# Fetching 2 of every 128 row columns row by row from two hardware queues in a spectral convolution with sampled attention

## The chip, the cores and the metric

The kernel runs on one core of a Trainium2 chip. The metric is device microseconds for one execution. Engine names are those of the profile: PE is TensorE's matmuls, PEld its weight loads, DVE is VectorE, ACT is ScalarE, POOL is GpSimd, SP is SyncE. SPq and ACTq mark DMA instructions that SP's and ACT's sequencers issue themselves.

## The reference

The input is x, 8 images of 64 channels and 256x256 pixels, in float32. The first layer adds to x a spectral convolution of its group norm: a DCT over both axes, 32x32 low and 32x32 high modes mixed over the channels by two weight tensors, and the DCT back. The second layer works on the group norm of that sum:

```
Q, K, V = 1x1 convolutions (64 -> 64 channels); off = 1x1 convolution of Q (64 -> 2*4)
rx = clip(gx + off[:, r, 0], 0, W-1).astype(int32)      # r = 0..3
ry = clip(gy + off[:, r, 1], 0, H-1).astype(int32)
Kg, Vg = K, V at pixel (ry, rx)                          # 4 sampled pixels for each pixel
attn = sigmoid(sum_c(Q * Kg) / 8)
out  = sum_r(attn * Vg)
x    = x + out
```

So each pixel takes four rows of K and V from pixels that are known only at run time: 8 * 65536 * 4 rows of 128 floats (512 bytes).

## The kernel before, in words

**Tiling.** A group is 512 pixels (two image rows), laid out as 128 partitions by J = 4 pixels. With R = 4 samples a group has NG = 16 row columns: in one column each of the 128 partitions takes one row of 512 bytes. There are 128 groups in an image and 1024 in all. `slots` walks them in turns of TURN = 8 slots, unrolled; a slot is one group, u is its place in the turn.

**Two images at once.** While the attention of image b runs over its 128 groups, the first layer of image b+1 is prepared in the same slots, in four stages of 32 slots (4 turns): stage a, row DCT (`rowdct`, `keep_rowdct`); stage b, column DCT and mixing of modes (`stage_b`); stage c, DCT back and the sum x1 (`stage_c`); stage d, K and V rows of the next image, stored to a table in HBM (`kv`, `keep_kv`). Before the loop over images the first image is prepared alone, and beside the last image's attention nothing is prepared.

**One slot, engine by engine.** Every engine has its own hand-written order, and an engine executes it strictly in that order; semaphores tie the engines. In slot G:
- PE: `front(G+1)` (query and offsets, four matmuls), `finish(G-2)` (transposes of the result), then the stage's matmuls.
- DVE: `front(G+1)` (eight small operations from offsets to row indices `idx`), the stage's part, `finish(G-2)`, `attend(G-1)`: it waits for the gathered rows, then product (L794), sum to scores (L798), after ACT's sigmoid the weighted product (L800), and the sum (L803).
- ACT: `front(G+1)` (copies the query out of PSUM, `qs`), the stage's copies, `attend(G-1)` (query back to PSUM, `ps_a<-qs`; sigmoid of the scores, L976).
- POOL: `gather(G)`, 16 indirect DMAs (L430), one for each column, into one of RR = 4 row buffers. It waits for `idx` of the group and for the attention of group G-4 (`pv_done`), which frees the buffer.
- SP: `store_and_load` (stores group G-4, loads group G+2) and the stage's loads.

In stage b the order on PE is column DCT of slot s, which waits for ACT's copies `T1s` of slot s, then a transpose, then the mixing of slot s-1 (32 small matmuls, L485); ACT's `keep_mixed` waits for that mixing before ACT goes on to `attend`. In stage c ACT's copies `Vs` start PE's `columns` and `planes` in the same way, and DVE's `add_planes` waits for them. In stage d ACT copies four groups of K and V (`kvs`), PE being at most two ahead of it, and stores them.

Of the kernel before, what the change touches and what calls it, by code (L numbers as in the profile page):

```python
# [34 lines left out]
I32 = mybir.dt.int32  # L35
# [5 lines left out]
P = 128  # L41
# [3 lines left out]
R = 4  # L45
# [11 lines left out]
KV = 2 * C  # L57
QO = C + 2 * R


# [6 lines left out]
C_GY = C_GX + NG  # L67
C_GM = C_GY + GROUPS + 1
C_END = C_GM + P


def shape_constants():
# [24 lines left out]
    t[:, C_GX:C_GX + NG] = np.repeat(px % W, R, axis=1)  # L97
    s = np.arange(GROUPS + 1) % GROUPS
    t[:, C_GY:C_GY + GROUPS + 1] = (GP // W) * s[None, :] + (J * p // W)[:, None]
    c = np.arange(C)  # L100
# [30 lines left out]
def uses(s, u, ring):  # L131

    return (s - u) // TURN * (TURN // ring) + u // ring + 1


# [22 lines left out]
def spectral_conv_and_sampled_attention(nc, x, w1, w2, Wq, bq, Wk, bk, Wv, bv, Wo, bo, consts, out):  # L158
    ctx = ExitStack()
    with ctx:  # L160
# [42 lines left out]
        above = sb("above", [P, 2, NG])  # L203
        rows = sb("rows", [P, RR, NG, KV])
        prod = sb("prod", [P, NG, C])
# [9 lines left out]
        ofs = sb("ofs", [C, 2, MODES])  # L215
        V = sb("V", [MODES, C, 2, MODES])
        Vs = sb("Vs", [2 * MODES, 2, KH])
        x1o = sb("x1o", [P, 2, 2, GP])
        xd = sb("xd", [C + 1, 2, 4, GP])
        kvs = sb("kvs", [P, 2, 4, J * KV])  # L220
        Us = kvs[:, 0, 0:2, 0:W]
# [19 lines left out]
        ps_y = bank("ps_y")  # L241
        ps_m = bank("ps_m")
        ps_a = bank("ps_a")
        ps_b = [bank(f"ps_b{i}") for i in range(3)]
# [14 lines left out]
        idx_ready = sem("idx_ready")  # L259
        gathered = [sems(f"gathered{u}_", 2) for u in range(RR)]  # L260
        prod_done = sem("prod_done")
# [43 lines left out]
        def lead(eng):  # L305

            eng.wait_ge(consts_loaded, 16)

        block = ctx.enter_context(nc.Block())


        @block.sync
        def _(sp):
# [35 lines left out]
            def load_x1(G, u):  # L351
# [3 lines left out]
                             ).then_inc(xg_loaded[u], 16)  # L355

            def store_out(G, u):
                ready = value(sp, G + 1)
                lead(sp)
                sp.wait_ge(out_ready, ready)  # L360
                b, s = G >> GROUP_BITS, G & (GROUPS - 1)
                if not isinstance(G, int):
                    b = b.with_bounds(max_val=B - 1)
                sp.dma_start(out_v[bass.ds(b, 1), :, bass.ds(s, 1), :].rearrange("b c s f -> c (b s f)"),
                             xg[0:C, u, :]).then_inc(out_stored[u], 16)

            def store_and_load(G, u, load=True):
                if not isinstance(G, int) or G >= 4:
                    store_out(G - 4, (u - 4) % TURN)
                if load:  # L370
                    load_x1(G + 2, (u + 2) % TURN)


# [3 lines left out]
            x1_complete(0)  # L377
            load_x1(0, 0)
            load_x1(1, 1)
            slots(sp, lambda s, u: load_groups(0, s, u), first=True)  # L380

            def batch(b, par):
                n = b + 1
                G0 = GROUPS * b
                if isinstance(b, int) and b == B - 1:
                    def slot(s, u):
                        store_and_load(G0 + s, u, load=not (isinstance(s, int) and s >= GROUPS - 2))
                    slots(sp, slot, last=True, count=GROUPS)
                    return

                def slot_a(s, u):
                    store_and_load(G0 + s, u)
                    load_planes(n, s, u, 0)

                def slot_b(s, u):
                    store_and_load(G0 + SEG + s, u)
                    load_mixing(n, s, u)

                def slot_c(s, u):
                    store_and_load(G0 + 2 * SEG + s, u)  # L400
                    load_planes(n, s, u, 1)

                def slot_d(s, u):
# [3 lines left out]
                    load_groups(n, s, u)  # L407

                slots(sp, slot_a, first=isinstance(b, int) and b == 0)
# [12 lines left out]
        def _(pool):  # L422
            def gather(G, u, par):
# [4 lines left out]
                at_least(pool, pv_done, used)  # L428
                for k in range(NG):
                    nc.gpsimd.indirect_dma_start(  # L430
                        out=rows[:, u % RR, k, :], out_offset=None, in_=tab[par],
                        in_offset=bass.IndirectOffsetOnAxis(ap=idx[:, u % RR, k:k + 1], axis=0),
                    ).then_inc(gathered[u % RR][k * 2 // NG], 16)

            def batch(b, par):

                stored = value(pool, 16 * (SEG // 2) * (b + 1))
                lead(pool)
                for k in range(2):
                    pool.wait_ge(kv_stored[k], stored)  # L440
                slots(pool, lambda s, u: gather(GROUPS * b + s, u, par),
# [6 lines left out]
        def _(pe):  # L448
# [113 lines left out]
            def front(G, u, par):  # L562
# [20 lines left out]
            pe.wait_ge(weights_loaded, 16 * 8)  # L583
            pe.wait_ge(memsets_done, 10)
            for i in range(3):
# [72 lines left out]
        def _(dve):  # L658
            v_ = nc.vector
            v_.memset(ones[:, :], 1.0).then_inc(memsets_done, 1)  # L660
            v_.memset(xg[C:C + 1, :, :], 1.0).then_inc(memsets_done, 1)
            v_.memset(xd[C:C + 1, :, :, :], 1.0).then_inc(memsets_done, 1)
            v_.memset(norm[C:C + 1, 0:C], 0.0).then_inc(memsets_done, 1)
            v_.memset(norm[C:C + 1, C:C + 1], 1.0).then_inc(memsets_done, 1)
# [4 lines left out]
            v_.memset(Vs[:, :, :], 0.0).then_inc(memsets_done, 1)  # L669
            dve.wait_ge(memsets_done, 10)  # L670
            dve.wait_ge(consts_loaded, 16)
# [90 lines left out]
            def front(G, s, u):  # L762
# [22 lines left out]
                v_.scalar_tensor_tensor(out=idx[:, u % RR, :], in0=posr[:, 1, :], scalar=float(W), in1=posr[:, 0, :],  # L785
                                        op0=ALU.mult, op1=ALU.add).then_inc(idx_ready, 1)

            def attend(G, u):
                v = u % RR
                for k in range(2):  # L790
                    dve.wait_ge(gathered[v][k], 16 * (NG // 2) * uses(G, u, RR))
                dve.wait_ge(q_staged, G + 1)
# [76 lines left out]
        def _(act):  # L869
# [38 lines left out]
            def stage_channels(n, s, u):  # L908
                k = SEG * n + s
                act.wait_ge(memsets_done, 10)  # L910
                at_least(act, u_ready, k)
# [52 lines left out]
            def front(G, u):  # L964
                act.wait_ge(qo_ready, G + 1)
                act.wait_ge(pos_step, 7 * G + 2)
                at_least(act, q_staged, G - RR + 1)
                copy(qs[:, u % RR, :].rearrange("p (j c) -> p j c", j=J),
# [29 lines left out]
            def batch(b, par):  # L998
# [4 lines left out]
                def main(G, u, prepare=None, has_next=True):  # L1003
# [4 lines left out]
                    if not isinstance(G, int) or G >= 1:  # L1008
                        attend(G - 1, (u - 1) % TURN)

                if isinstance(b, int) and b == B - 1:
                    slots(act, lambda s, u: main(G0 + s, u, None, not (isinstance(s, int) and s == GROUPS - 1)),
# [51 lines left out]
```

## Time and profile before

| what | value |
|---|---|
| three runs | 21237.75, 21275.8, 21277.65 us (median 21275.8) |
| the profiled execution's own time | 21239.17 us |
| its span | 21237.4 us |
| busy: POOL, DVE, PE, ACT | 15463.8, 9322.9, 8676.1, 2224.4 us |
| indirect DMAs of POOL | 16384 |
| first group's gather starts | 768.4 us |

The span is the profiled execution from its first to its last instruction; the profile's views describe that one execution. Busy time leaves out what the sequencers themselves do: registers, branches, semaphores and issuing DMAs. "Idle before <- X" in a row is how long the engine stood still before that instruction, and X what ended it.

### The profile page before, as it was taken

The numbers are of one execution on the slowest core, as the hardware profiler recorded it, in microseconds if no ns is written. First come the engines' busy times: TensorE is split into PE (matmuls) and PEld (weight loads), VectorE is DVE, ScalarE is ACT, GpSimd is POOL, SyncE is SP. The second block draws the span as 40 slices with busy tenths as digits, with TensorE's granted clock in tenths as the row PEclk, the third lists the DMA queues.
The fourth block names the chain that finished last, engine by engine and source line by source line (L and its number), as shares of the span: only waits on it lengthen the run. The fifth ranks groups of instructions, "written<-read, shape, count | busy, mean of one in ns | idle before, by whom it ended". The sixth has DMA issues, their size and how long they took to land.

```text
span 21237.4 us, 180338 instructions
## 1 busy us (share of the span) xinstructions
PE 8676.1 (41%) x46214; PEld 7904.3 (37%) x46214; DVE 9322.9 (44%) x15602; ACT 2224.4 (10%) x6515; POOL 15463.8 (73%) x16388
## 2 busy tenths in 40 slices
PE   8635353443534434353443534435353443511111
PEld 8634253442534334243343524335243342411111
DVE  2244544445444444444444454444544445433433
ACT  1100010001100011000110001100011000100000
POOL 0477777777777777777777777777777777777777
PEclk9555555555555555555555555555555555555555
DMA  6445453444535444354443534445453454522222
GB/s 162 147 104 114 117 145 106 109 115 124 143 96 115 114 127 140 92 118 115 133 129 97 119 114 137 120 103 114 118 142 110 106 115 120 146 76 66 65 66 63
DMA packets 2122777, 2422.53 MB, mean 114 GB/s; under 512 B 1368592, under 2 KB 1368592, under 8 KB 2122384
## 3 DMA queue, kind: packets, MB, share of 16 engines
q0 software_dynamic: 524288, 1074.79, 20.1%
q1 hardware_dynamic: 1426064, 940.34, 18.9%
q10 hardware_dynamic: 172032, 402.69, 5.0%
q8 instruction: 182, 2.98, 0.1%
q14 instruction: 211, 1.73, 0.0%
HBM read 1879.67 MB, written 536.87 MB: 114 GB/s over the span
## 4 chain that ended last, share of the span: by engine, by line
POOL 72%; issue 23%; PE 3%; POOLq 1%; DVE 1%; DMA 0%; ACT 0%; SPq 0%; DVEq 0%; ACTq 0%
POOL rows L430 72%; PE ps_b L540 1%; PE ps_b L485 1%; PE ps_b L463 1%; POOLq L148 0%; DMA rows<-kv_rows,idx 0%; POOLq L155 0%; PE ps_b L523 0%; DVE prod L794 0%; DVE score L798 0%; DVE prod L800 0%; DMA x<-x1o 0%; PE ps_b L472 0%; DVE x1o L702 0%; ACT T1s L871 0%
## 5 line engine op out<-in xcount | busy, mean ns | idle before, releaser
L430 POOL DMA_INDIRECT rows<-kv_rows,idx x16384 | 15463.6, 944 | 5760.7 <-issue 4990.9
L578 PE MATMUL ps_y<-cst,ysum 128*64 128x128 f32 x4096 | 1058.1, 414 | 12215.0 <-issue 6992.4
L794 DVE TENSOR_TENSOR prod<-rows,ps_a 128x1024 f32<-128x1024 f32 x1024 | 1250.4, 1221 | 9915.7 <-DMA rows<-kv_rows,idx 6858.8
L578 PEld LDWEIGHTS ps_y<-cst,ysum 128*64 128x64 f32 x4096 | 551.0, 158 | 12462.5 <-issue 12387.5
L568 PE MATMUL ps_qo<-wqo,xg 65*128 65x72 f32 x8192 | 2118.2, 437 | 12.5 <-ACT wqo L871 7.2
L568 PEld LDWEIGHTS ps_qo<-wqo,xg 65*128 65x128 f32 x8192 | 2002.5, 328 | 169.7 <-issue 158.7
L540 PE MATMUL ps_b<-wkv,xd 65*128 65x128 f32 x8192 | 1953.5, 440 | 1.1 <-DMA xd<-x 1.1
L803 DVE TENSOR_REDUCE ysum<-prod 128x256 f32<-128x1024 f32 x1024 | 1929.9, 1885 | 35.0
L540 PEld LDWEIGHTS ps_b<-wkv,xd 65*128 65x128 f32 x8192 | 1934.4, 330 | 9.5 <-DMA xd<-x 1.3
L485 PE MATMUL ps_b<-xds,wm 128*64 128x2 f32 x16384 | 1843.8, 249 | 0.1
L485 PEld LDWEIGHTS ps_b<-xds,wm 128*64 128x64 f32 x16384 | 1822.9, 203 | 49.5 <-issue 49.5
L800 DVE TENSOR_TENSOR prod<-rows,ps_a 128x1024 f32<-128x1024 f32 x1024 | 1250.8, 1221 | 259.4 <-ACT ps_a L976 259.4
L976 ACT ACTIVATE ps_a<-score 128x16 f32<-128x16 f32 x1024 | 191.9, 187 | 10356.9 <-DVE score L798 10356.9
L798 DVE TENSOR_REDUCE score<-prod 128x16 f32<-128x1024 f32 x1024 | 1249.1, 1220 | 35.0
L809 DVE TENSOR_TENSOR xg<-ps_y,xg 64x512 f32<-64x512 f32 x1024 | 1087.0, 1062 | 61.4 <-DVE bn L675 50.0
L463 PEld LDWEIGHTS ps_b<-cst,xa 128*128 128x128 f32 x4096 | 901.3, 333 | 18.0 <-issue 9.8
L871 ACT ACTIVATE kvs<-ps_b 128x512 f32<-128x512 f32 (+1 forms) x1280 | 709.8, 554 | 1876.1 <-PE ps_b L540 1494.6
L463 PE MATMUL ps_b<-cst,xa 128*128 128x64 f32 x4096 | 896.8, 415 | 9.9 <-DMA xa<-in_x 9.9
L871 ACT ACTIVATE qs<-ps_qo 128x256 f32<-128x256 f32 x1024 | 393.4, 384 | 3471.8 <-DVE pos L771 3433.2
L702 DVE TENSOR_TENSOR x1o<-ps_b,xa 128x512 f32<-128x512 f32 x512 | 329.6, 685 | 556.5 <-PE ps_b L523 553.2
L523 PE MATMUL ps_b<-kvs,cst 64*128 64x256 f32 x2048 | 541.3, 643 | 7.1 <-DVE x1o L702 6.7
L523 PEld LDWEIGHTS ps_b<-kvs,cst 64*128 64x128 f32 x2048 | 430.0, 322 | 71.9 <-DVE x1o L702 18.1
(75 smaller groups left out, 4450.5 us busy)
## 6 DMA issues: line engine op xcount, KB each, us to landing
xa<-in_x SPq DMA_DIRECT2D x512, 512.0 KB, 4.1
wm<-in_L_conv_weights SPq DMA_DIRECT2D x256, 1024.0 KB
kv_rows<-kvs ACTq DMA_DIRECT2D x256, 1024.0 KB
rows<-kv_rows,idx POOLq DMA_INDIRECT x16384
x<-x1o ACTq DMA_DIRECT2D x256, 512.0 KB, 2.8
xg<-x SPq DMA_DIRECT2D x1024, 128.0 KB, 3.1
xd<-x SPq DMA_DIRECT2D x256, 512.0 KB, 5.4
out_x<-xg SPq DMA_DIRECT2D x1024, 128.0 KB
```

The lines of the kernel that those rows point to most:

```text
L430: nc.gpsimd.indirect_dma_start(out=rows[:, u % RR, k, :], out_offset=None, in_=tab[par], in_offset=bass.IndirectOffsetOnAxis(ap=idx[:, u % ...
L463: last = mm_(T[:, v, i, :], xa[:, u % RP, i, a:a + P], Dr[:, j, :], start=(j == 0), stop=(j == 1))
L485: last = mm_(ps_b[1][0:C, 2 * kw:2 * kw + 2], wm[:, u // 2 % 2, :, MODES * (u % 2) + kw], xds[:, u % 2, kw, :], start=True, stop=True)
L540: last = mm_(ps_b[i % 2][:, KV * j:KV * (j + 1)], px[:, j, :], wkv[:, :], start=True, stop=True)
L568: last = mm_(ps_qo[u % 2][:, QO * j:QO * (j + 1)], px[:, j, :], wqo[:, par, :], start=True, stop=True)
L578: last = nc.tensor.transpose(ps_y[0:C, P * j:P * (j + 1)], ysum[:, j, :], ident)
L794: v_.tensor_tensor(prod[:, :, :].rearrange("p (j r) c -> p j r c", j=J), rows[:, v, :, 0:C].rearrange("p (j r) c -> p j r c", j=J), q_px, ...
L798: v_.tensor_reduce(score[:, :], prod[:, :, :], axis=AX.X, op=ALU.add).then_inc(score_ready, 1)
L800: v_.tensor_tensor(pv[:, :, :], rows[:, v, :, C:KV], attn.unsqueeze(2).broadcast_to([P, NG, C]), op=ALU.mult).then_inc(pv_done, 1)
L803: v_.tensor_reduce(ysum[:, :, :], pv[:, :, :].rearrange("p (j r) c -> p j c r", j=J), axis=AX.X, op=ALU.add)\
L809: v_.tensor_tensor(x1_px, ps_y[0:C, :].rearrange("c (j p) -> c j p", j=J), x1_px, op=ALU.add)\
L871: return nc.scalar.activation(o, i, ACT.Copy)
```

## The change: two columns of each turn by other queues

In the last group of a turn (u = 7, LAST) POOL issues 14 indirect DMAs, not 16. The last two columns (both of the pixel column j = 3, samples 2 and 3) are taken by SP and ACT, one column each, as 128 DMAs of one row: 1 partition, 512 bytes, at an address in a register. For that the indices of these two columns must be known a turn earlier: SP loads x1 of group LAST a second time (`xe`, `load_early`), PE makes its offsets beside group u = 0 (`off_early`), DVE turns them to indices (`early_front`, eight small operations), PE transposes them to 2 partitions beside group u = 1, and ACT copies them to `idxt`. In each of the slots u = 1 to 7, SP and ACT then load 18 or 19 of these indices from SBUF to registers and issue as many DMAs (`take_rows`). Group LAST has a row buffer of its own, the fifth, so that its rows may land over the whole turn. To make room in SBUF, V now lies in the memory of xd, which is not in use at that time. `table_complete`, which POOL had alone, is now also waited for by SP and ACT at the start of an image.

```diff
+LAST = TURN - 1
+HELPED = NG - 2
+SPREAD = TURN - 1
...
+def buffer_of(u):
+    return RR if u == LAST else u % RR
...
+def cut(i):
+    return P * i // SPREAD
...
+        def take_rows(eng, engine, which, landed, G, u, par):
+            if u == 0:
+                return
+            ready, used = value(eng, (G - u) // TURN + 1), value(eng, G - u)
+            lead(eng)
+            eng.wait_ge(idxt_ready, ready)
+            at_least(eng, pv_done, used)
+            _, picked = nc.values_load_multi_w_load_instructions(
+                idxt[which:which + 1, cut(u - 1):cut(u)], engines=[engine], min_val=0, max_val=H * W - 1,
+                skip_runtime_bounds_check_because="the positions are clamped to the image")
+            for k, pixel in enumerate(picked):
+                p = cut(u - 1) + k
+                eng.dma_start(rows[p:p + 1, RR, HELPED + which, :], tab[par][bass.ds(pixel, 1), :]).then_inc(landed, 16)
...
@@ sync
                 if load:
                     load_x1(G + 2, (u + 2) % TURN)
+                    if (u + 2) % TURN == 0:
+                        load_early(G + 2)
...
                 def slot_a(s, u):
                     store_and_load(G0 + s, u)
                     load_planes(n, s, u, 0)
+                    help_gather(G0 + s, u)
@@ gpsimd
-                for k in range(NG):
+                v = buffer_of(u)
+                for k in range(HELPED if u == LAST else NG):
@@ tensor, front
+                if u == 0:
+                    loaded = value(pe, 2 * G + 16)
+                    lead(pe)
+                    pe.wait_ge(xe_loaded, loaded)
+                    last = mm_(off_early, xe[:, :].rearrange("c (p j) -> c j p", j=J)[:, EARLY, :], wqo[:, par, C:QO],
+                               start=True, stop=True)
+                if u == 1:
+                    ready = value(pe, (G - 1) // TURN + 1)
+                    lead(pe)
+                    pe.wait_ge(idxe_ready, ready)
+                    last = nc.tensor.transpose(idx_early, idxe[:, :], ident)
@@ vector, front
+                if u == 0:
+                    early_front(G, s)
@@ vector, attend
+                if u == LAST:
+                    dve.wait_ge(rows_from_sp, 16 * P * ((G - LAST) // TURN + 1))
+                    dve.wait_ge(rows_from_act, 16 * P * ((G - LAST) // TURN + 1))
@@ scalar, front
+                if u == 1:
+                    at_least(act, rows_from_sp, 16 * P * ((G - 1) // TURN))
+                    at_least(act, rows_from_act, 16 * P * ((G - 1) // TURN))
+                    copy(idxt[:, :], idx_early).then_inc(idxt_ready, 1)
@@ scalar, main
                     if not isinstance(G, int) or G >= 1:
                         attend(G - 1, (u - 1) % TURN)
+                    take_rows(act, mybir.EngineType.Activation, 1, rows_from_act, G, u, par)
```

What moves on the engines. POOL, the first turn of the first image (L430 before, L510 after is the indirect DMA; the rest is the loop's control): before,

```order
L421 UNCONDITIONAL_BRANCH
L430 DMA rows<-kv_rows,idx 128x128 x128
L123 UNCONDITIONAL_BRANCH
L123 ISA
L430 DMA rows<-kv_rows,idx 128x128 x16
```

and after the change:

```order
L500 UNCONDITIONAL_BRANCH
L510 DMA rows<-kv_rows,idx 128x128 x126
L127 UNCONDITIONAL_BRANCH
L127 ISA
L510 DMA rows<-kv_rows,idx 128x128 x16
```

Of the 128 indirect DMAs of a turn 126 are left. ACT, one slot of stage b (T1s, V and ofs are the stage's copies, `ps_a<-score` is the sigmoid; V is called xd in the change): before,

```order
L976 ACTIVATE ps_a<-score 128x16 [waits score_ready]
L871 ACTIVATE qs<-ps_qo 128x256 [waits q_staged,pos_step,qo_ready]
L871 ACTIVATE T1s<-T 128x2x64 [waits coldct_done]
L871 ACTIVATE T1s<-T 128x2x64
L871 ACTIVATE V<-ps_b 32x2x64 [waits of_transposed]
L871 ACTIVATE ofs<-ps_b 64x64 [waits of_transposed,mixed]
L871 ACTIVATE ps_a<-qs 128x256 [waits pv_done,q_copied]
```

and after the change, the 18 pairs of ISA and DMA cut to one:

```order
L1099 ACTIVATE ps_a<-score 128x16 [waits score_ready]
L362 TENSOR_LOAD idxt [waits pv_done,idxt_ready,consts_loaded]
L367 ISA
L367 DMA rows<-kv_rows 1x128
...
L988 ACTIVATE qs<-ps_qo 128x256 [waits q_staged,pos_step,qo_ready]
L988 ACTIVATE T1s<-T 128x2x64 [waits coldct_done]
L988 ACTIVATE T1s<-T 128x2x64
L988 ACTIVATE xd<-ps_b 32x2x64 [waits of_transposed]
L988 ACTIVATE ofs<-ps_b 64x64 [waits of_transposed,mixed]
L988 ACTIVATE ps_a<-qs 128x256 [waits pv_done,q_copied]
```

Between the sigmoid of one group and the query copy of the next stand now one register load and 18 or 19 pairs of an address computation (ISA) and a DMA. On SP the same sequence stands behind the stores and loads of each slot.

## Rows read from the trace of the kernel before

**Rows 1.** The page: busy time, share and instructions; the chain that ended last, by engine.

```profile
PE 8676.1 (41%) x46214; PEld 7904.3 (37%) x46214; DVE 9322.9 (44%) x15602; ACT 2224.4 (10%) x6515; POOL 15463.8 (73%) x16388
POOL 72%; issue 23%; PE 3%; POOLq 1%; DVE 1%; DMA 0%; ACT 0%; SPq 0%; DVEq 0%; ACTq 0%
```

**Rows 2.** POOL's groups of instructions: busy, mean ns, idle before, what ended it.

```profile
L430 POOL DMA_INDIRECT rows<-kv_rows,idx x16384 | 15463.6, 944 | 5760.7 <-issue 4990.9 <-DMA kv_rows<-kvs 768.0 <-DVE prod L800 1.8
```

**Rows 3.** Stages a to d beside image 1: length, busy of PE, PEld, DVE, ACT, POOL; clock, DMA share, GB/s.

```profile
3325.60:3964.80 639.20, 197.87 (x896) 188.11 (x896) 297.37 (x495) 49.05 (x163) 483.15 (x512) 0.50 0.35 93
3964.80:4604.00 639.20, 359.39 (x2746) 327.68 (x2746) 272.62 (x478) 59.26 (x225) 483.18 (x512) 0.50 0.57 118
4604.00:5243.60 639.60, 198.40 (x707) 149.38 (x708) 337.69 (x558) 53.66 (x192) 483.53 (x513) 0.50 0.40 117
5243.60:5882.90 639.30, 332.35 (x1429) 323.19 (x1427) 257.39 (x419) 117.41 (x236) 483.28 (x513) 0.50 0.51 146
```

**Rows 4.** Timeline of a slot in stage b: start us, us, engine, line, operation [idle before].

```profile
9131.22 0.38 ACT L871 ACTIVATE qs<-ps_qo 128x256 f32<-128x256 f32 x1 [3.43 <-DVE pos L771]
...
9133.03 7.21 PE L485 MATMUL ps_b<-xds,wm 128*64 128x2 f32 x64
...
9140.40 0.37 ACT L871 ACTIVATE ps_a<-qs 128x256 f32<-128x256 f32 x1
9140.90 1.22 DVE L794 TENSOR_TENSOR prod<-rows,ps_a 128x1024 f32<-128x1024 f32 x1 [6.33 <-ACT ps_a L871]
...
9142.15 1.22 DVE L798 TENSOR_REDUCE score<-prod 128x16 f32<-128x1024 f32 x1
...
9143.41 0.19 ACT L976 ACTIVATE ps_a<-score 128x16 f32<-128x16 f32 x1 [2.64 <-DVE score L798]
...
9147.02 0.38 ACT L871 ACTIVATE qs<-ps_qo 128x256 f32<-128x256 f32 x1 [3.43 <-DVE pos L771]
```

**Rows 5.** Timeline of a slot in stage c.

```profile
7471.81 0.38 ACT L871 ACTIVATE qs<-ps_qo 128x256 f32<-128x256 f32 x1 [4.94 <-DVE pos L771]
...
7472.50 0.34 ACTq L926 DMA_DIRECT2D x<-x1o  x1
...
7475.61 1.29 DVE L702 TENSOR_TENSOR x1o<-ps_b,xa 128x512 f32<-128x512 f32 x2 [1.86 <-PE ps_b L523]
...
7478.38 1.03 DVE L809 TENSOR_TENSOR xg<-ps_y,xg 64x512 f32<-64x512 f32 x1
```

**Rows 6.** Timeline of a slot in stage d.

```profile
8129.09 0.38 ACT L871 ACTIVATE qs<-ps_qo 128x256 f32<-128x256 f32 x1 [3.51 <-DVE pos L771]
...
8131.77 0.60 ACT L871 ACTIVATE kvs<-ps_b 128x512 f32<-128x512 f32 x1 [2.30 <-PE ps_b L540]
...
8137.37 0.60 ACT L871 ACTIVATE kvs<-ps_b 128x512 f32<-128x512 f32 x1 [1.27 <-PE ps_b L540]
...
8138.14 0.38 ACTq L952 DMA_DIRECT2D kv_rows<-kvs  x1
...
8138.63 0.39 ACT L871 ACTIVATE ps_a<-qs 128x256 f32<-128x256 f32 x1 [0.67 <-ACT kvs L871]
```

**Rows 7.** Timeline of a slot in stage a.

```profile
6194.24 0.62 ACT L871 ACTIVATE T<-ps_b 128x128 f32 x2 [3.85 <-PE ps_b L463]
...
6194.65 0.48 ACT L871 ACTIVATE ps_a<-qs 128x256 f32<-128x256 f32 x1
...
6203.72 1.22 DVE L794 TENSOR_TENSOR prod<-rows,ps_a 128x1024 f32<-128x1024 f32 x1 [9.66 <-DMA rows<-kv_rows,idx]
```

**Rows 8.** Timeline of SP: its first short loads, and DMAs of two slots of stage b.

```profile
5.02 0.53 SPq L320 DMA_DIRECT2D wob<-in_L_conv_Wo  x1
5.60 0.28 SPq L321 DMA_DIRECT2D wob<-in_L_conv_bo  x1
...
9151.66 0.47 SPq L354 DMA_DIRECT2D xg<-x  x1
9156.20 4.95 SPq L338 DMA_DIRECT2D wm<-in_L_conv_weights  x2
```

More of the change, by code:

```diff
@@ L67 @@
 C_GY = C_GX + NG
[L68 removed]
+C_GM = C_GY + GROUPS + TURN
 C_END = C_GM + P
@@ L133, in uses, with buffer_uses @@
     return (s - u) // TURN * (TURN // ring) + u // ring + 1
+def buffer_of(u):
+    return RR if u == LAST else u % RR
+def buffer_uses(G, u):
+    v = buffer_of(u)
+    turns = (G - u) // TURN
+    return 2 * turns + u // RR + 1 if v < RR - 1 else turns + 1
+def cut(i):
+    return P * i // SPREAD
 def is_end(s):
@@ L203, in spectral_conv_and_sampled_attention @@
         above = sb("above", [P, 2, NG])
-        rows = sb("rows", [P, RR, NG, KV])
+        rows = sb("rows", [P, RR + 1, NG, KV])
+        xe = sb("xe", [C + 1, GP])
+        pose = sb("pose", [P, 2, 2])
+        posei = sb("posei", [P, 2, 2], I32)
+        poser = sb("poser", [P, 2, 2])
+        abovee = sb("abovee", [P, 2, 2])
+        idxe = sb("idxe", [P, 2])
+        idxt = sb("idxt", [2, P], I32)
         prod = sb("prod", [P, NG, C])
@@ L259, in spectral_conv_and_sampled_attention @@
         idx_ready = sem("idx_ready")
-        gathered = [sems(f"gathered{u}_", 2) for u in range(RR)]
+        gathered = [sems(f"gathered{u}_", 2) for u in range(RR + 1)]
+        xe_loaded = sem("xe_loaded")
+        early_step = sem("early_step")
+        idxe_ready = sem("idxe_ready")
+        idxt_ready = sem("idxt_ready")
+        rows_from_sp = sem("rows_from_sp")
+        rows_from_act = sem("rows_from_act")
         prod_done = sem("prod_done")
@@ L309, in lead, with table_complete @@
             eng.wait_ge(consts_loaded, 16)
+        def table_complete(eng, b):
+            stored = value(eng, 16 * (SEG // 2) * (b + 1))
+            lead(eng)
+            for k in range(2):
+                eng.wait_ge(kv_stored[k], stored)
+        def take_rows(eng, engine, which, landed, G, u, par):
+            if u == 0:
+                return
+            ready, used = value(eng, (G - u) // TURN + 1), value(eng, G - u)
+            lead(eng)
+            eng.wait_ge(idxt_ready, ready)
[6 more added lines that the diff above has]
+                eng.dma_start(rows[p:p + 1, RR, HELPED + which, :], tab[par][bass.ds(pixel, 1), :]).then_inc(landed, 16)
         block = ctx.enter_context(nc.Block())
@@ L355, in load_x1, with load_early @@
                              ).then_inc(xg_loaded[u], 16)
+            def load_early(G):
+                read = value(sp, G - TURN + 1)
+                lead(sp)
+                at_least(sp, qo_ready, read)
+                sp.dma_start(xe[0:C, :], x1[bass.ds(G + LAST, 1), :, :].rearrange("g c f -> c (g f)")
+                             ).then_inc(xe_loaded, 16)
             def store_out(G, u):
@@ L378, in _ @@
             load_x1(0, 0)
+            load_early(0)
             load_x1(1, 1)
@@ L384, in batch, with help_gather @@
                 G0 = GROUPS * b
+                table_complete(sp, b)
+                def help_gather(G, u):
+                    take_rows(sp, mybir.EngineType.SP, 0, rows_from_sp, G, u, par)
                 if isinstance(b, int) and b == B - 1:
@@ L428, in gather @@
                 at_least(pool, pv_done, used)
-                for k in range(NG):
+                v = buffer_of(u)
+                for k in range(HELPED if u == LAST else NG):
                     nc.gpsimd.indirect_dma_start(
-                        out=rows[:, u % RR, k, :], out_offset=None, in_=tab[par],
+                        out=rows[:, v, k, :], out_offset=None, in_=tab[par],
                         in_offset=bass.IndirectOffsetOnAxis(ap=idx[:, u % RR, k:k + 1], axis=0),
-                    ).then_inc(gathered[u % RR][k * 2 // NG], 16)
+                    ).then_inc(gathered[v][k * 2 // NG], 16)
             def batch(b, par):
[L437 to L440, printed above, removed]
+                table_complete(pool, b)
                 slots(pool, lambda s, u: gather(GROUPS * b + s, u, par),
```

48 lines of the change are left out of this document (40 added, 8 removed).

## Prediction, made before the changed kernel ran

> **What bounds the kernel now.** I read the page's shares and its chain first, then POOL's groups, then busy time by stage, then one slot of each stage in the timeline. In the chain [rows 1] the reader is to see one engine and nothing else: POOL holds 72% and "issue" 23%, together 95%. POOL's one group says what that is [rows 2]: 16384 indirect DMAs of 944 ns, with 4990.9 us of issue time between them. That is (15463.6 + 4990.9) / 16384 = **1.2485 us for each DMA**. It waited for anything else once, 768.0 us, while the first image was prepared, and 1.8 us for DVE. 768 + 16384 * 1.2485 = 21224 us, which is the span but for 13 us. The four stages [rows 3] show that it makes no difference to POOL what the others do: 483 us busy and 512 or 513 DMAs in each 639 us, whether the DMA engines are busy 35% or 57%. So a group takes POOL 16 * 1.2485 = 19.98 us and a turn of eight 159.8 us, and the other engines only have to keep up.
>
> How near are they to not keeping up? In stage a DVE stands still 9.66 us in a slot for rows that have not landed [rows 7], and POOL is always one whole group, 19.98 us, ahead of what DVE waits for. ACT and DVE can therefore fall behind by about 9.7 + 20.0 = **29.6 us** before POOL lacks an index.
>
> **What is removed.** In 1024 / 8 = 128 turns two indirect DMAs go: 256 * 1.2485 = **319.6 us**, if POOL stays the bound. A turn is then 126 * 1.2485 = 157.3 us. The bytes do not change, and rows 3 show that other transfers do not slow POOL, so I take the rate as fixed.
>
> **What is added, with cover.** PE gets one matmul and one transpose in a turn, DVE eight operations on 2 columns, SP one more load of 128 KB. PE is busy 359 us of 639 at most, DVE 338 [rows 3], and both do this work in slots in which, as shown below, ACT is late or POOL slow; if that cover were gone, it would be some 2 us in a turn. The waits of SP and ACT for the finished table at an image's start end when ACT's last store of the slot before has landed; POOL waited for the same before and shows no time for it after the first image [rows 2]. SP now queues its stores and loads behind row DMAs: in a turn of stage b it issues eight stores and eight loads of about 0.5 us and four pairs of weight loads that hold it 4.95 us [rows 8], some 28 us, and its rows take the time worked out below, 81 us. Together that is 109 of 157 us, and it loads two groups ahead. SP keeps up.
>
> **What is added without cover: ACT.** In seven of eight slots ACT issues its 128 / 7 = 18.3 rows right behind the sigmoid, and its sequencer does nothing else meanwhile. Queued behind them are the query copy and the stage's copies, on which PE waits in stages b to d, and the next sigmoid, on which DVE waits. Call the time of one such batch r.
>
> What a slot needs from the query copy to the next sigmoid once nothing is waited for but the stage's own chain, x, and what a slot without rows needs from one query copy to the next, y:
> - Stage b [rows 4]: x = 9143.41 - 9131.22 = 12.2 us, of which 7.21 are the mixing on PE, which cannot begin before ACT's copies of that slot; 2.51 are DVE's product and sum ahead of the sigmoid. y = 9147.02 - 9131.22 = 15.8; the 3.6 us more are DVE's second half, beside which rows can run.
> - Stage c [rows 5]: DVE is ready for the product 7478.38 + 1.03 - 7471.81 = 7.6 us after the query copy; with the 2.5 of rows 4, x = 10.1, and with 3.6 more y = 13.7.
> - Stage d [rows 6]: copies come 1.87 us apart, the pace of PE (5.60 us for three). With rows ahead, PE has two done: copies at 0.4, 1.0, 2.8 and 4.7, then 1.26 to the query, 0.5 and 2.51: x = 8.9. y = 9.54 + 0.5 + 2.51 + 3.6 = 16.2.
> - Stage a [rows 7]: PE's row DCT is done during the rows; 0.4 + 0.41 + 0.5 + 2.51: x = 3.8, y about 11. The last image has no stage, x is shorter still.
>
> A turn bound by ACT takes 7 (x + r) + y.
>
> **The size of r.** No DMA of one row and no register load is in this trace; both are bounded.
> - The DMA itself: SP's shortest is 0.28 us, its other one on 8 partitions 0.53 [rows 8]; ACT's own are 0.34 and 0.38 [rows 5, 6]. I take 0.34, from the same sequencer.
> - Around it: between SP's two loads 0.05 us pass [rows 8]; around ACT's store, which like the new DMAs has its address worked out, 0.17 before and 0.11 after [rows 6]. I take 0.18. A row then is 0.52 us, between 0.33 and 0.81.
> - The load of 18 registers: from one short access to SBUF, 0.19 us like the sigmoid on 16 columns [rows 4], to one such access for each register, 18.3 * 0.19 = 3.5. I take the middle, 1.8, and 0.3 for the two waits ahead of it.
>
> r = 18.3 * 0.52 + 1.8 + 0.3 = **11.6 us**. Stage b: 7 * 23.8 + 15.8 = 182.4, 25.1 over POOL's 157.3. Stage c: 7 * 21.7 + 13.7 = 165.6, 8.3 over. Stage d: 7 * 20.5 + 16.2 = 159.7, 2.4 over. Stage a: about 119, so there POOL is the bound and ACT catches up. An image's stages lose 4 * (25.1 + 8.3 + 2.4) = 143.2 us, less the 29.6 of lead, 113.6; seven images 795. ACT's copy of the indices, once a turn like a query copy of 0.4, adds 0.4 * 12 * 7 = 34. The sum: 795 + 34 - 320 = **+509 us**. The profiled execution took 21239.2 us (its span 21237.4), at the low end of the runs shown, whose median is 21275.8; so 21748, and I say 21750.
>
> The bounds: r = 18.3 * 0.33 + 0.2 + 0.1 = 6.3 leaves POOL the bound everywhere, 20920. r = 18.3 * 0.81 + 3.5 + 0.3 = 18.6 gives stages b, c, d and a 74, 57, 51 and 10 over, 7 * 4 * 193 = 5400 and 26300 in all; that takes every cost at its worst.
>
> **A rule weighed.** The trace has no register load; its nearest row makes it 0.2 to 3.5 us [rows 4]. The Trainium skill, "Runtime: NRT & Kernel Launch", section "Instruction fetch mechanics", says that a register load takes about 200 ns for each register even in bulk. By that the load would be an estimated 3.7 us in place of 1.8, r 13.5 and the sum about 22840. No run here shows it yet. Because it speaks of loads from HBM and these come from SBUF, it is a rival and not the forecast.
>
> **Rivals.**
> - **POOL stays the bound** (faster, 20920). It decides at r = 9.1: there 7r + 101.2 in stage b exceeds 157.3 by 7.4 a turn, which the lead of 29.6 just carries over four turns, and c and d are under 157.3. For it: with 0.28 for the DMA and 0.1 around it, r is 7.0 plus the load, and a DMA of one row is a smaller job than any in the trace. Against: the two DMAs that ACT issues already take 0.34 and 0.38, and both are whole 128-partition transfers that are the faster kind, if SP's 0.47 to 0.53 on fewer partitions are the comparison [rows 8].
> - **Each register costs an access** (slower, more): 3.5 us, r = 13.3, stages b, c and d 37.0, 20.2 and 14.3 over; 7 * (4 * 71.5 - 29.6) = 1795, with 34 and -320: 22750.
> - **A row costs what SP's small loads cost**, 0.53 + 0.18 = 0.71: r = 15.1, 49.6, 32.8 and 26.9 over; 7 * (437 - 29.6) = 2853: 23810.
> - **It does not matter**: r falls between 9 and 10, where gain and loss cancel. That POOL issues as many DMAs as before is excluded, 126 of 128 stand in its order.
>
> **How the numbers follow.** The forecast has 0.38, POOL as the bound 0.33, the dear register load 0.15, the dear row 0.10, no matter 0.04. Faster by over 0.2% (about 43 us, what a measurement of this kernel can tell from none) is the first rival alone: 0.33; the same 0.04; slower 0.63. The range reaches from the first rival, 20900, over the dear register load to 23300, short of the dear row, and so leaves out about 0.15. Both signs have weight; the forecast's own range is 21300 to 22500.
>
> **What the changed profile would show.** POOL's group must have 16128 indirect DMAs at 1.2485 us. If I am right, POOL no longer has issue time alone: it waits for DVE's indices, most in stage b, some in stage c, next to nothing in stage a or beside the last image; ACT's row DMAs stand back to back 0.5 us apart, the batch takes about 11.6 us, and the wait of DVE's product ends with ACT's query copy, no longer with the gathered rows. In stage b four turns would take about 700 us, not 639. I am wrong in size if the pitch of the rows or the length of the register load differs; wrong in kind if POOL's waits stay near zero and each stage takes 629 us, or if DVE's product waits for the last rows of SP or ACT at group LAST.

## The result, and the profile of the changed kernel

The changed kernel takes 22202.43 us (median of 4 runs, 22190.43 to 22204.13), the kernel before beside it 21276.72 us: a ratio of **1.0438, 95% interval 1.042 to 1.0456**. It is slower, and by more than the 21750 us that I forecast. The profiled execution took 22190.43 us with a span of 22188.5, so against the profiled execution of before (21239.2 us) the sum to explain is +951 us.

The chain that ended last, by engine and by line:

```profile
ACTq 26%; POOL 21%; issue 17%; PE 16%; DVE 10%; ACT 3%; DMA 1%; DVEq 0%; POOLq 0%; SPq 0%
POOL rows L510 21%; ACTq L367 15%; ACTq L362 10%; PE ps_b L561 7%; PE ps_b L616 5%; DVE score L915 3%; DVE prod L911 3%; PE ps_b L599 2%; PE ps_b L589 1%; ACT kvs L988 1%; DVE xg L926 1%; DVE x1o L790 1%; DVE bn L763 1%; ACT ps_a L988 1%; PE ps_b L548 1%
```

POOL has gone from 72% to 21% [rows 1]. In its place stand ACT's queue with the issue of rows (L367) and the register load (L362), and behind them the matmuls and vector steps that each slot now runs in a row. SPq, which issues just as many rows, has 0%.

POOL's group (busy, mean ns, idle and what ended it), and the busy time of the same four stages as in [rows 3], each again 32 groups of POOL long (length, PE, PEld, DVE, ACT, POOL; clock, DMA share, GB/s):

```profile
L510 POOL DMA_INDIRECT rows<-kv_rows,idx x16128 | 15220.0, 944 | 6955.6 <-issue 6032.3 <-DMA kv_rows<-kvs 765.4 <-DVE prod L917 157.1
```

```profile
3451.20:4080.60 629.40, 200.84 (x905) 190.32 (x905) 304.82 (x524) 44.28 (x164) 475.67 (x505) 0.50 0.36 99
4080.60:4780.50 699.90, 345.59 (x2624) 315.11 (x2624) 270.51 (x506) 59.60 (x221) 475.55 (x504) 0.50 0.63 107
4780.50:5444.10 663.60, 211.38 (x840) 162.54 (x840) 332.94 (x571) 53.58 (x200) 475.70 (x505) 0.50 0.38 112
5444.10:6152.30 708.20, 352.27 (x1455) 330.33 (x1455) 272.93 (x478) 115.81 (x246) 475.63 (x505) 0.50 0.48 134
```

256 indirect DMAs are gone and one still takes 944 ns [rows 2], but POOL is idle for 1195 us longer. The row names "issue" for most of it, but the trace shows what POOL waited for: after its first DMA it stands still for over 1 us 237 times, and 230 of these end 0.76 to 0.78 us after DVE has written the group's indices (`idx`, L873). The other 7 stand at the start of an image. Stage a takes 629 us for 504 DMAs, 1.2488 us each: there POOL still bounds. Stages b, c and d take 700, 664 and 708 us for the same number. I had forecast 700 for b; c comes out near its 662, and d, for which I had 639, is the longest. But these windows follow POOL, which runs ahead of the others: c's begins with a turn of 173.7 us that still has stage b's pace, and d's begins with stage c's end (178.6 us) and closes with a turn of 188.3 us, in which POOL waits at the next image's start. So c's agreement says little; the turns of each stage are told apart further below. The granted clock is 0.50 in all of them, as before: TensorE stays at the lower of its two levels (1.2 GHz), and the clock has no part in this.

Two slots of stage b in ACT's timeline (start, length; what stood before it in brackets). `rows<-kv_rows x18` is a batch of row DMAs:

```profile
7174.85 0.19 ACT L1099 ACTIVATE ps_a<-score 128x16 f32<-128x16 f32 x1 [2.64 <-DVE score L915]
...
7176.87 7.29 ACTq L367 DMA_DIRECT2D rows<-kv_rows  x18
...
7184.50 0.38 ACT L988 ACTIVATE qs<-ps_qo 128x256 f32<-128x256 f32 x1 [9.46 <-issue]
...
7196.68 0.19 ACT L1099 ACTIVATE ps_a<-score 128x16 f32<-128x16 f32 x1 [2.64 <-DVE score L915]
...
7201.11 7.10 ACTq L367 DMA_DIRECT2D rows<-kv_rows  x18
...
7208.55 0.38 ACT L988 ACTIVATE qs<-ps_qo 128x256 f32<-128x256 f32 x1 [11.68 <-issue]
```

From query copy to sigmoid: 7196.68 - 7184.50 = 12.18 us, the x = 12.2 of the prediction. From sigmoid to query copy, r: 9.65 us in the first slot and 11.87 in the second. The rows take the same time in both, 7.1 to 7.3 us, that is 0.39 to 0.41 us each where I had taken 0.52. What differs is the time between the sigmoid and the first row, 1.83 against 4.24 us. That is the register load:

```profile
L362 SPq TENSOR_LOAD <-idxt x896: 1562/3970/7476, 767.8 to 22109.4; - x180
L362 ACTq TENSOR_LOAD <-idxt x896: 1642/4072/5145, 789.8 to 22162.8; - x180
```

(Durations in ns: least, median, most.) ACT's load by the group u of the turn, medians over the 128 turns:

| u | 1 | 2 | 3 | 4 | 5 | 6 | 7 |
|---|---|---|---|---|---|---|---|
| first row | 0 | 18 | 36 | 54 | 73 | 91 | 109 |
| registers | 18 | 18 | 18 | 19 | 18 | 18 | 19 |
| load, us | 1.67 | 4.07 | 1.66 | 4.27 | 4.05 | 4.08 | 4.25 |

It is fast where the first row is a multiple of four (0 and 36).

The last group of a turn is longer still. ACT's timeline at the end of a turn, in stage b and in stage d:

```profile
7131.74 0.19 ACT L1099 ACTIVATE ps_a<-score 128x16 f32<-128x16 f32 x1 [2.64 <-DVE score L915]
7136.36 7.30 ACTq L367 DMA_DIRECT2D rows<-kv_rows  x19
7146.60 0.27 ACT L988 ACTIVATE idxt<-ps_qo 2x128 int32<-2x128 f32 x1 [14.67 <-issue]
7146.77 0.36 ACT L988 ACTIVATE qs<-ps_qo 128x256 f32<-128x256 f32 x1
...
8518.80 7.52 ACTq L367 DMA_DIRECT2D rows<-kv_rows  x19
8529.33 1.28 ACT L988 ACT_TABLE_LOAD   x1 [15.55 <-issue]
8530.63 0.27 ACT L988 ACTIVATE idxt<-ps_qo 2x128 int32<-2x128 f32 x1
8530.80 0.36 ACT L988 ACTIVATE qs<-ps_qo 128x256 f32<-128x256 f32 x1
```

Between the end of the last row (7136.36 + 7.30 = 7143.66) and the copy of the next indices lie 2.94 us; in stage d 3.01, and a load of the function table of 1.28 us more. Two things stand there: ACT's wait until all rows of the turn have landed, and the branch at the end of the loop body back to its start (the backward branch; it is taken when another pass follows).

### The profile page after: what moved, and what is told of

It reads as the page before. It is cut to its first block, busy times and chain, and to the rows that moved or that the text cites. A ratio compares the mean times of both kernels' runs of the same rounds, so it can differ in the third digit from the quotient of the medians.

```text
span 22188.5 us, 287633 instructions
## 1 busy us (share of the span) xinstructions
PE 8837.6 (40%) x46598; PEld 7981.6 (36%) x46598; DVE 9445.9 (43%) x16627; ACT 2183.3 (10%) x6643; POOL 15220.3 (69%) x16132
## 3 DMA queue, kind: packets, MB, share of 16 engines
q14 instruction: 1537, 12.59, 0.2%
q8 instruction: 185, 3.03, 0.1%
## 4 chain that ended last, share of the span: by engine, by line
ACTq 26%; POOL 21%; issue 17%; PE 16%; DVE 10%; ACT 3%; DMA 1%; DVEq 0%; POOLq 0%; SPq 0%
POOL rows L510 21%; ACTq L367 15%; ACTq L362 10%; PE ps_b L561 7%; PE ps_b L616 5%; DVE score L915 3%; DVE prod L911 3%; PE ps_b L599 2%; PE ps_b L589 1%; ACT kvs L988 1%; DVE xg L926 1%; DVE x1o L790 1%; DVE bn L763 1%; ACT ps_a L988 1%; PE ps_b L548 1%
## 5 line engine op out<-in xcount | busy, mean ns | idle before, releaser
L510 POOL DMA_INDIRECT rows<-kv_rows,idx x16128 | 15220.0, 944 | 6955.6 <-issue 6032.3
L616 PE MATMUL ps_b<-wkv,xd 65*128 65x128 f32 x8192 | 2027.7, 442 | 974.9 <-ACT kvs L988 959.0
L917 DVE TENSOR_TENSOR prod<-rows,ps_a 128x1024 f32<-128x1024 f32 x1024 | 1250.2, 1221 | 258.6 <-ACT ps_a L1099 257.6
L589 PE MATMUL ps_b<-cst,Vs 64*128 64x256 f32 x512 | 306.0, 698 | 1532.6 <-ACT Vs L988 1531.9
L780 DVE TENSOR_SCALAR xds<-ps_b,rstd 64x32 f32<-64x32 f32 x512 | 128.3, 251 | 1805.3 <-PE ps_b L548 1774.5
L548 PE MATMUL ps_b<-cst,T1s 128*64 128x32 f32 x2048 | 166.0, 299 | 1540.0 <-ACT T1s L988 1536.9
```

The source lines that it names most:

```text
L510: nc.gpsimd.indirect_dma_start(out=rows[:, v, k, :], out_offset=None, in_=tab[par], in_offset=bass.IndirectOffsetOnAxis(ap=idx[:, u % RR, ...
L616: last = mm_(ps_b[i % 2][:, KV * j:KV * (j + 1)], px[:, j, :], wkv[:, :], start=True, stop=True)
```

## Experiments

The kernel before took 21237 to 21238 us beside most of these runs, and 21277 to 21278 (median) beside e_same, e_long and the changed kernel above; across these it is the ratios that can be compared.

**Is it ScalarE's rows?** Three kernels take parts of the change away. e_none fetches no rows; in e_sp and e_act one engine alone fetches its column and POOL keeps the other (TAKEN is empty, the first or the second of the two columns); the waits for rows that nobody fetches go with them.

```diff
-                for k in range(HELPED if u == LAST else NG):
+                for k in [k for k in range(NG) if u != LAST or k not in TAKEN]:
@@ e_none and e_act: sync
-                    take_rows(sp, mybir.EngineType.SP, 0, rows_from_sp, G, u, par)
@@ e_none and e_sp: scalar
-                    take_rows(act, mybir.EngineType.Activation, 1, rows_from_act, G, u, par)
```

> Everything that the change added stays (the early matmul, the early positions on VectorE, their transpose and copy, the fifth row buffer, the waits for the finished table), but no row is fetched by SyncE or ScalarE and GpSimd fetches all 16 columns again. Theory (ScalarE's batches of rows are the cost): GpSimd is the bound as before, 16384 DMAs at 1.2485 us, 21240 to 21290 us. Rival (the added steps around the rows cost the time, through the waits at an image's start or VectorE's and TensorE's extra work): over 21700 us, with GpSimd waiting for indices in stages b to d.

> SyncE fetches column 14 of group LAST row by row as in the changed kernel; GpSimd keeps column 15, ScalarE fetches none. Theory (ScalarE is the cost): GpSimd is the bound, 16256 DMAs, 128 x 1.2485 = 160 us less than the kernel before, 21240 - 160 = 21080 us, each stage 634 us. Rival (SyncE's rows are the cost: they delay its loads and stores, or the rows land late): over 21700 us, and VectorE's product waits for rows.

> ScalarE fetches column 15 row by row as in the changed kernel; GpSimd keeps column 14, SyncE fetches none. Theory (ScalarE is the cost): stages b, c and d stay at about 700, 665 and 708 us since GpSimd does not set them; stage a and the last image get 1.2485 us a turn longer, (7 x 4 + 16) x 1.2485 = 55 us: 22190 + 55 = 22245 us. Rival (SyncE's rows are the cost): near 21080 us. Rival (the two engines' row DMAs hinder each other): between, and ScalarE's pitch of rows falls under 0.38 us.

| kernel | us | ratio | 95% interval |
|---|---|---|---|
| e_none | 21237.75 | 1.0 | 0.999 to 1.0009 |
| e_sp | 21079.01 | 0.9925 | 0.9909 to 0.9942 |
| e_act | 22260.79 | 1.0481 | 1.0464 to 1.0499 |

POOL's group in e_sp and then in e_act:

```profile
L511 POOL DMA_INDIRECT rows<-kv_rows,idx x16256 | 15342.1, 944 | 5721.2 <-issue 4955.0 <-DMA kv_rows<-kvs 765.9 <-DVE prod L917 0.3
```

```profile
L511 POOL DMA_INDIRECT rows<-kv_rows,idx x16256 | 15339.8, 944 | 6910.1 <-issue 6037.6 <-DMA kv_rows<-kvs 766.9 <-DVE prod L917 104.4
```

The same POOL work in both, 1189 us more idle time in e_act. SyncE's column is worth the 160 us that POOL's pitch gives it (21238.31 - 21079.01 = 159.3), the steps around the rows cost nothing, and ScalarE's column alone makes the whole loss. "SP keeps up" holds for one column.

**Does the place of the load's first index set its time?** One line, which moves ACT's and SyncE's batches alike:

```diff
 def cut(i):
-    return P * i // SPREAD
+    return 4 * (P // 4 * i // SPREAD)
```

> Only the cuts of the 128 rows move, from 18, 36, 54, 73, 91, 109 to 16, 36, 52, 72, 88, 108, so that each of the seven register loads begins at a multiple of four indices (16 bytes) in its partition. In the changed kernel's trace the two loads that begin at such a place (index 0 and 36) take 1.65 us, the five others 4.0 to 4.3. Theory (the start decides, and ScalarE's time sets stages b to d): all seven loads take 1.5 to 1.9 us, a turn of ScalarE falls by 5 x 2.45 = 12.3 us, stage b by about 50 us, stages c and d to near GpSimd's 629 to 640: 7 images x 130 = 915 us less, 21150 to 21400 us. Rival (the place in the turn decides, not the start): the five loads stay at 4 us and the time at 22190. Rival (the loads fall, but ScalarE's sequencer is not the bound): the loads fall and the time stays at 22190.

**21101.95 us, ratio 0.9936 (0.992 to 0.9953)**: faster than the kernel before. The load on ACT, and a slot of stage b:

```profile
L362 ACTq TENSOR_LOAD <-idxt x896: 1180/1432/2612, 788.5 to 21070.9; - x180
```

```profile
7051.97 0.19 ACT L1099 ACTIVATE ps_a<-score 128x16 f32<-128x16 f32 x1 [2.64 <-DVE score L915]
7053.54 6.49 ACTq L367 DMA_DIRECT2D rows<-kv_rows  x16
7060.35 0.38 ACT L988 ACTIVATE qs<-ps_qo 128x256 f32<-128x256 f32 x1 [8.20 <-issue]
```

A load of 16 registers takes 1.20 us and one of 20 takes 1.43 to 1.44 (medians by u), less than the 1.65 of 18 that I had expected, so that the time came out 48 us under my range. Batches now also end at a multiple of four, and no run takes start and length apart; that the start counts by itself is shown by the table above, where 18 registers take 1.66 or 4.05 to 4.08 us. A turn of stage b falls from 184 to 169.5 us, stages c and d to POOL's 157. Moving five of the six cut points by one to three rows turns a loss of 4.4% into a gain of 0.6%.

**Is the 3 us at a turn's end the wait for landed rows?** ACT's wait for landed rows is replaced by one for a semaphore that SyncE raises when it has issued its last batch of the turn, with the register load in it:

```diff
                 if u == 1:
-                    at_least(act, rows_from_sp, 16 * P * ((G - 1) // TURN))
-                    at_least(act, rows_from_act, 16 * P * ((G - 1) // TURN))
+                    at_least(act, idxt_read, (G - 1) // TURN)
@@ take_rows
+            if which == 0 and u == LAST:
+                eng.sem_inc(idxt_read, 1)
```

> The changed kernel, but ScalarE's copy of the next turn's indices no longer waits until all rows of both engines have landed: its own register loads stand ahead of it in its program, and SyncE tells by a semaphore of its own that its last load is done. In the changed kernel's trace ScalarE stands 3.0 us at that wait after the last batch of a turn (its next query copy follows the sigmoid 15.5 us later in group 7, 12.1 us in groups 2, 4, 5 and 6). Theory (a wait that my prediction left out of r, and ScalarE sets stages b to d): 3 us less in each of 12 turns of 7 images, 250 us: about 21930 us, 21880 to 22000. Rival (it hides another wait: VectorE's product of group 7 needs the same rows): 22190 us.

**22166.46 us, ratio 1.0437 (1.042 to 1.0455)**: no change, and my theory falls. The gap is where it was:

```profile
7127.33 7.30 ACTq L368 DMA_DIRECT2D rows<-kv_rows  x19
7137.60 0.27 ACT L991 ACTIVATE idxt<-ps_qo 2x128 int32<-2x128 f32 x1 [14.73 <-issue]
```

7137.60 - 7134.63 = 2.97 us, and the profile names "issue", not a DMA. That leaves the branch. In the changed kernel ACT's first record behind a taken branch of a stage's loop comes 2.3 to 2.8 us later, behind one not taken at once (0.0). In the kernel before, in e_none and in e_sp, whose ACT has no rows in the loop, the median over all branches is 0.2 us; in e_act it is 2.5. SP shows the same the other way round: 2.6 us in e_sp, 0.2 in e_act. Of the two queues that fetch instructions one moves 1.73 MB before and 12.59 MB after, the other 2.98 and 3.03.

**Is it the branch?** ScalarE's loops get longer bodies, so that six of seven taken branches of stages b to d in an image go; e_same is the changed kernel again, beside it.

```diff
-                slots(act, slot_b, first=True)
+                long_slots(act, slot_b, True, 3)
...
-                slots(act, slot_c, first=True)
+                long_slots(act, slot_c, True, 3)
...
-                slots(act, slot_d)
+                long_slots(act, slot_d, False, 2)
@@ new
+def long_slots(eng, body, first, per):
+    lo = TURN if first else 0
+    if first:
+        for u in range(TURN):
+            body(u, u)
+    with eng.Fori(0, (SEG - lo) // (TURN * per)) as t:
+        for k in range(TURN * per):
+            body(TURN * per * t + lo + k, k % TURN)
```

> The changed kernel once more, beside the next run on the same chip: 1.0438 times the kernel before, 22165 us where that takes 21237.

> The changed kernel, but ScalarE's loops in stages b, c and d run over longer bodies: three turns in one pass after the first turn in b and c, two passes of two turns in d. Work, order and waits are the same; only six of the seven backward branches that ScalarE takes in these stages of an image go. In the changed kernel's trace ScalarE's first record after a taken branch of the stage loops comes 2.3 to 2.6 us later, after one not taken at once; in the kernel before, whose ScalarE has no rows in the loop, 0.2 us. Theory (the taken branch in a loop with the rows in it costs 2.5 us, and ScalarE sets these stages): 6 x 2.5 x 7 = 105 us less than the changed kernel beside it, and up to 18 more where a table load in d stands once for two turns: about 22050 us, ratio 1.0380 to 1.0395. Rival (the stall is for the code of so many row DMAs, wherever it stands): stalls of 2.5 us in the middle of the long bodies and the time of the changed kernel, 1.0438.

e_same: 22200.84 us, 1.0434 (1.0418 to 1.045). **e_long: 22044.06 us, 1.036 (1.0345 to 1.0374)**, 157 us less. Where a turn ends without a branch, in stage b of e_long:

```profile
7085.68 7.51 ACTq L378 DMA_DIRECT2D rows<-kv_rows  x19
7094.50 0.27 ACT L999 ACTIVATE idxt<-ps_qo 2x128 int32<-2x128 f32 x1 [13.12 <-DMA rows<-kv_rows]
```

The gap is 7094.50 - 7093.19 = 1.31 us instead of 2.94, and now it ends with the landing of the rows. So both stood there at the same time, and the longer one, the branch, hid the other: this is why taking the wait away alone gave nothing. The first turn of stage b, which ends without a taken branch in every one of these kernels, shows the same: there the gap is 1.08 us in the changed kernel and 0.44 in e_late. No batch of rows has a new stall inside (the longest step from row to row is 0.93 us, in the changed kernel 0.98).

The gain is larger than the 105 to 123 us that I expected, but not for my reason. A branch less uncovers the wait for the rows, so it gives 2.94 - 1.31 = 1.63 us and not 2.5, 42 * 1.63 = 68 us in all. Table loads give another 36 (80 in the changed kernel, 52 here, at 1.28 us each). The rest, some 53 us, goes mostly with the other slots of stages b and c, which became 0.2 us shorter on the mean: before the load, in the rows and behind the last row, less than 0.1 us each. Why they did is not shown.

**Is it the place of the batch?** In stage b alone ACT takes its rows right after the copies that PE's mixing waits for (`between` is its `take_rows`, which no longer stands behind attend there):

```diff
             def stage_b(n, s, u, between=None):
                 if not is_end(s):
                     stage_rows(n, s)
+                if between:
+                    between()
```

> The changed kernel, but in stage b alone ScalarE takes its rows right after the copies that TensorE's mixing waits for, so that they run beside the 7.2 us of mixing instead of behind the sigmoid. The number of register loads and row DMAs stays. Theory (it is the place of the batch that costs, since ScalarE's batch stands in the chain from sigmoid to query copy to mixing): a slot of stage b falls from 24.2 to about 19.5 us, under GpSimd's 19.7, its four turns from 725 to about 630 us, c and d stay: 7 x 95 = 665 us less, 21515 us, 21450 to 21700. Rival (ScalarE's own work is too much wherever it stands): 22190 us.

**21512.44 us, ratio 1.0129 (1.0113 to 1.0146)**, as expected to 3 us. ACT's timeline of a slot of stage b:

```profile
6822.17 0.38 ACT L988 ACTIVATE qs<-ps_qo 128x256 f32<-128x256 f32 x1 [3.51 <-DVE pos L859]
6822.45 0.50 ACT L988 ACTIVATE T1s<-T 128x128 f32 x2
6827.10 7.32 ACTq L367 DMA_DIRECT2D rows<-kv_rows  x19
6834.54 0.37 ACT L988 ACTIVATE xd<-ps_b 32x128 f32 x1 [11.59 <-issue]
...
6837.87 0.19 ACT L1101 ACTIVATE ps_a<-score 128x16 f32<-128x16 f32 x1 [2.64 <-DVE score L915]
6841.57 0.38 ACT L988 ACTIVATE qs<-ps_qo 128x256 f32<-128x256 f32 x1 [3.51 <-DVE pos L859]
```

The slow load and all 19 rows are still there, and the slot takes 6841.57 - 6822.17 = 19.4 us, where the same slot of a turn took 24.6 (12.2 + 12.4, medians): they run beside the mixing, and behind the sigmoid ACT waits again for DVE's positions alone, as in [rows 4].

**The three together** (aligned cuts, the wait of e_late, stage b's rows beside the mixing), and then one column more:

> The three edits together: cuts at multiples of four, the index copy that doesn't wait for the rows, and stage b's rows beside the mixing. Theory (with r near 9 and b hidden no stage but the end of c is over GpSimd's 157.3 us a turn): GpSimd is the bound, 21239 - 320 = 20920 us, at most 20960. Rival (ScalarE stays late somewhere): near the 21102 us of the aligned cuts alone.

**20919.41 us, ratio 0.985 (0.9834 to 0.9867)**: the fastest of all, and to 3 us the time that POOL's 126 DMAs a turn give.

```profile
L513 POOL DMA_INDIRECT rows<-kv_rows,idx x16128 | 15221.0, 944 | 5683.1 <-issue 4916.1 <-DMA kv_rows<-kvs 766.1 <-DVE prod L920 0.6
```

Its idle time is (5683.1 - 766.1) / 16128 = 0.305 us for each DMA, as in [rows 2]: nothing is waited for any more.

e_more is e_best with a third column taken from POOL, and SyncE fetches two of them:

```diff
-HELPED = NG - 2
+HELPED = NG - 3
@@ sync
+                    for which in range(2):
+                        take_rows(sp, mybir.EngineType.SP, which, rows_from_sp, G, u, par)
```

> The same with a third column of group 7 taken from GpSimd: SyncE fetches two of them, two batches in each slot, GpSimd 13 of 16. If SyncE keeps up: GpSimd at 125 DMAs a turn, 21239 - 3 x 160 = 20760 us. Against it: with aligned cuts SyncE waited some 8200 us in all, about 64 us a turn, and a second column costs it some 62 us a turn, more behind the weight loads of stage b, where a batch took 13.4 us instead of 6.2; if it falls behind there, its loads of the next groups come late and the time is 20800 to 21100 us, with waits of TensorE for xg in stage b.

**22654.39 us, ratio 1.0666 (1.0649 to 1.0684)**, far beyond the 20800 to 21100 that I had for the bad case. The chain that ended last, and SP's timeline in stage b:

```profile
SPq 57%; issue 23%; POOL 9%; PE 5%; DVE 3%; DMA 2%; ACTq 1%; ACT 1%; DVEq 0%; POOLq 0%
```

```profile
7442.07 14.25 SPq L368 DMA_DIRECT2D rows<-kv_rows  x32
...
7459.39 6.67 SPq L399 DMA_DIRECT2D wm<-in_L_conv_weights  x2
7467.92 22.15 SPq L368 DMA_DIRECT2D rows<-kv_rows  x40
...
7493.95 17.59 SPq L368 DMA_DIRECT2D rows<-kv_rows  x40
```

SP waits for nothing in this stretch; it is the bound, with 193 us for a turn of stage b. I had counted its instructions at the pace of rows that stand behind nothing, and named the slower ones behind weight loads without putting them into the sum: forty rows (two batches with a register load between them) behind a pair of weight loads take 22.15 us where forty without take 17.59.

## Why the prediction was right and wrong

The forecast, ScalarE's sequencer as the new bound in the stages with work of their own, is what happened, and e_sp, e_act and e_hide_b show it from three sides. Step by step:

- **POOL's term, -320 us, and the additions with cover: right.** e_best, bound by POOL alone, is 317 us under the kernel before; e_none is 0.6 us under it. That SP keeps up was right for one column.
- **x: right in b and c, near in d.** Medians of 12.2, 10.0 and 9.4 us where I had 12.2, 10.1 and 8.9.
- **r = 11.6: right as a mean, wrong in its parts.** Over u = 1 to 7 it is 11.8 us in stage b. A row takes 0.39 instead of 0.52 us: 18.3 * 0.13 = 2.4 less. The load takes 3.4 instead of 1.8: 1.6 more. The branch, which I did not have at all, adds 2.5 us once a turn, 0.36 for each batch. The remaining 0.6 us are small steps beyond the 0.3 that I had for them: the sigmoid itself takes 0.19, 0.34 lie between the last row and the query copy (7184.50 - 7184.16), and some more between load and rows. So the mean is right by luck: the errors cancel. I had set the pitch by ACT's large stores [rows 5, 6] and refused SP's shortest DMA [rows 8], which was nearer: a row DMA itself takes 0.22 to 0.23 us.
- **Stage d: the step that failed.** "7 * 20.5 + 16.2 = 159.7, 2.4 over" should have been 170.6, 13 over. There r is 12.6 on the mean, with 17.3 at u = 7 (the branch, the table load and the copy of the indices stand behind one another in the timeline above): 7 * 1.0 = 7 us more. x is half a microsecond longer in most slots and 12.6 us in slot u = 1, in sum another 7; y is 13.1 instead of 16.2, 3 less. That gives the 11. It was the stage nearest to POOL's pace, so a small error in r + x made its excess more than five times as large.
- **The end of stage c was not in the sum.** Its last turn takes 179 us, the two before it 167.5. No run takes apart what stands there (statistics, weights, table loads).
- **The lead: right in size, in part by luck.** Counted from one turn's first sigmoid to the next's, the first and last turns of b, the first of c and the last of d are together 28 us shorter than their stages' others, where I had 29.6 to give back. But I held the wait for the finished table at an image's start to cost nothing, and now POOL stands still there for 21.7 to 22.3 us in each of seven images, 154 of the 157 us that its row puts under "DVE prod L917". The start of image 2, on DVE, ACT and POOL:

```profile
6133.52 0.18 DVE L873 SCALAR_TENSOR_TENSOR idx<-posr 128x16 uint32<-128x16 f32 x1
...
6146.65 0.42 ACTq L1069 DMA_DIRECT2D kv_rows<-kvs  x1
...
6152.27 0.94 POOL L510 DMA_INDIRECT rows<-kv_rows,idx  x1 [22.22 <-DVE prod L917]
```

The group's indices lie ready from 6133.70 on, but ACT issues the table's last store only at 6146.65, and POOL's own wait for the table (`table_complete`) ends at 6151.17. That is 17 us for each image, some 120 us in all, an estimate from these times; no run takes this wait away. It has no term of its own below, where the sum goes by ACT's turns, but by this estimate POOL's lead would have given back more than my 29.6 without it.

The sum of the errors for seven images: stage d 7 * 4 * 11 = 308, the end of c 7 * 11.5 = 81, stages b and c 7 * 4 * (1.6 + 1.9) = 98, and the 34 for the copy of the indices, which lie in r already, to be taken off: 453, beside 951 - 509 = 442 measured.

Of the rivals, "each register costs an access" had the load's mean right (3.5 us, measured 3.4) and the row wrong. The mean is luck too: it mixes loads of 1.66 with loads of 4.05 us and more. The Trainium skill, "Runtime: NRT & Kernel Launch", section "Instruction fetch mechanics", gives about 200 ns for each register even in bulk. The loads that do not begin at a multiple of four agree, 4.07 / 18 = 0.226 us; those that do begin there do not agree, 1.20 / 16 = 0.075 us, and the measurement decides. The same section says that a taken branch whose target is not in the window of fetched code waits for the fetch; e_long and the branches of e_sp and e_act agree, with 2.5 us against 0.2.

"It does not matter" had its place wrong: by the prediction's own sum gain and loss cancel near r = 10.5 and not between 9 and 10, and e_aligned with r = 9.8 is 0.6% faster. "POOL stays the bound" had its point of decision at r = 9.1. The aligned cuts bring r to 9.8 on the mean, and their 21102 us lie above POOL's 20920 because of stage b alone, where 7 * (12.2 + 9.8) + 15.9 = 169.9 us a turn, measured 169.5 (15.9 is y there).

## What to carry to other kernels

Work given to an idle engine's queue is not free if it stands between two links of a chain: ACT was busy 10% of the time and still became the bound, because 12 us of issue stood between the sigmoid and the copies that PE and DVE waited for. Put such a batch where the engine waits for another one anyway (e_hide_b is 0.031 of the time before under the changed kernel, some 650 us without removing an instruction), and count its parts, load, rows and branch, one by one: here the cheapest to mend, the first index of a load, decided the sign. Before giving a queue more, look for what else it issues, as the rows behind SyncE's weight loads show.

## What the runs showed of the hardware

- A load of registers from SBUF takes 1.20 us for 16 and 1.44 for 20 if it begins at a multiple of four 32-bit words, 1.66 for 18, and 4.05 to 4.08 for 18 if it does not.
- A DMA of one row of 512 bytes takes ACT's and SP's sequencers 0.22 to 0.23 us, with its address 0.38 to 0.41; on SP it is slower behind weight loads (forty rows in 22.15 us instead of 17.59, e_more).
- A taken backward branch stalls ACT and SP 0.2 us with a loop body without row DMAs; with the 128 row DMAs in it, it stalls ACT 2.3 to 2.8 us and SP 2.6 us (median, e_sp).
- Two waits at one place hide each other: taking away ACT's wait for the rows gave nothing, and that wait became visible (1.31 us) when the branch was gone.
